# Two steps of a retention stage moved behind their neighbours in the order of ScalarE and TensorE

### Which function is being tuned?

```python
q = jnp.einsum('bld,hde->bhle', query, W_Q)
k = jnp.einsum('bld,hde->bhle', key, W_K)
v = jnp.einsum('bld,hde->bhle', value, W_V)
q = _xpos(q, downscale=False)
k = _xpos(k, downscale=True)
sim = jnp.einsum('bhnd,bhsd->bhns', q, k) * _decay_mask(L, H)[None]
ret = jnp.einsum('bhns,bhsd->bhnd', sim, v)
mu = ret.mean(axis=-1, keepdims=True)
var = ret.var(axis=-1, keepdims=True)
ret = (ret - mu) / jnp.sqrt(var + GN_EPS)
ret = ret.transpose(0, 2, 1, 3).reshape(B, L, D)
gate = jax.nn.silu(query @ g_w.T + g_b)
return ret * gate @ out_w.T + out_b
```

### What was edited?

On TensorE, the transposition of ret_retT is issued behind that of the gated result, not ahead of it, and so behind the signal `turned_in`. On ScalarE, the copy of ret_retT comes behind `put_first` and `put_second`, not ahead of them.

```diff
@@ retention, TensorE's step @@
                     last = nc.tensor.transpose(ps_a[:, T:2 * T], ctx[:, (b + 3) % G, :], c.ident[:])
-                if exists(i, b - 1):
-                    pe.wait_ge(retT_ready, i * G + b)
-                    nc.tensor.matmul(ps_o[:, 2, :], retT[:], c.ident[:], is_transpose=True, start=True, stop=True, skip_group_check=True)\
-                        .then_inc(ret_ready, 1)
                 if exists(i, b - 2):
                     pe.wait_ge(gated_ready, i * G + b - 1)
                     last = nc.tensor.transpose(ps_a[:, 2 * T:3 * T], gated[:, b % 2, :], c.ident[:])
                 if exists(i, b - 2) or exists(i, b + 3):
                     last.then_inc(turned_in, 1)
+                if exists(i, b - 1):
+                    pe.wait_ge(retT_ready, i * G + b)
+                    nc.tensor.matmul(ps_o[:, 2, :], retT[:], c.ident[:], is_transpose=True, start=True, stop=True, skip_group_check=True)\
+                        .then_inc(ret_ready, 1)
@@ retention, ScalarE's step @@
-                if exists(i, b - 1):
-                    act.wait_ge(pv_ready, i * G + b)
-                    nc.scalar.copy(retT[:], ps_o[:, 0, :]).then_inc(retT_ready, 1)
                 if exists(i, b + 2):
                     act.wait_ge(whole_ready, i * G + b + 3)
                     if i == 0 and b == -2:
@@
                     parts.put_first(nc, b % 2, qk[:, b % 2, :])
                     act.wait_ge(parts.rest_ready, i * G + b + 3)
                     parts.put_second(nc, b % 2)
+                if exists(i, b - 1):
+                    act.wait_ge(pv_ready, i * G + b)
+                    nc.scalar.copy(retT[:], ps_o[:, 0, :]).then_inc(retT_ready, 1)
```

### What does the profiler show before the change?

How to read it: one execution, slowest core, us unless ns; L and a number is a source line. 1 busy time by engine, 2 the same in 40 slices (tenths; PEclk the granted TensorE clock), 3 DMA queues, 4 the chain that set the end, 5 groups by cost and what they waited for, 6 DMA issues and landing times. The chain is left out here.

```text
span 2745.6 us, 49176 instructions
## 1 busy us (share of the span) xinstructions
PE 2146.6 (78%) x19467; PEld 1327.8 (48%) x19467; DVE 1933.9 (70%) x3209; ACT 1379.2 (50%) x2013; POOL 1369.9 (50%) x1035
## 2 busy tenths in 40 slices
PE   4888767775377699999889999899999986874703
PEld 1455555553145566666544554545545453553303
DVE  5565456987455456666558888988888885797576
ACT  1444425553255443333276666666667653441496
POOL 3442344665323000000059898898988987664001
PEclk7899888987588899999999999999999998887856
DMA  5332000000433130000022222222222221000001
GB/s 150 81 89 52 2 3 9 10 10 5 94 85 89 29 86 1 1 1 1 9 70 72 76 80 74 68 78 71 82 75 71 77 70 52 16 9 10 0 0 31
DMA packets 130563, 129.49 MB, mean 47 GB/s; under 512 B 21904, under 2 KB 126112, under 8 KB 127136
## 3 DMA queue, kind: packets, MB, share of 16 engines
q1 hardware_dynamic: 122784, 124.77, 15.9%
q10 hardware_dynamic: 7552, 1.58, 0.3%
HBM read 109.73 MB, written 16.58 MB: 46 GB/s over the span
## 5 line engine op out<-in xcount | busy, mean ns | idle before, releaser
L2249 POOL TENSOR_TENSOR mam_h<-mam_h,mam_c_all 128x1024 f32<-128x1024 f32 x256 | 657.5, 2582 | 89.6 <-DVE mam_h L2321 89.6
L2321 DVE TENSOR_TENSOR_SCAN mam_h<-mam_decay,mam_ps_b 128x1024 f32<-128x1024 f32 x256 | 574.4, 2275 | 98.7 <-PE mam_ps_b L1951 93.9
L1951 PEld LDWEIGHTS mam_ps_b<-mam_diag,mam_duT 64*128 64x128 f32 x4096 | 251.6, 190 | 220.0 <-DVE mam_h L2321 128.9
L2141 ACT ACTIVATE mam_decay<-mam_delta,mam_a_neg 128x508 f32<-128x508 f32 x512 | 331.3, 710 | 30.7 <-DVE mam_h L2321 26.4
L1951 PE MATMUL mam_ps_b<-mam_diag,mam_duT 64*128 64x128 f32 x4096 | 297.4, 287 | 55.5 <-DVE mam_h L2321 43.6
L789 DVE TENSOR_REDUCE at_top<-at_ps_s 128x8 f32<-128x1024 f32 x128 | 156.7, 1224 | 205.0 <-PE at_ps_s L512 204.7
L1970 PE MATMUL mam_ps_y<-mam_h,all_ident 64*64 64x512 f32 x2048 | 255.4, 614 | 11.8 <-POOL mam_h L2249 11.8
L1513 ACT ACTIVATE moe_silu<-moe_ps_g 128x512 f32<-128x512 f32 x144 | 85.9, 597 | 226.2 <-PE moe_ps_g L1456 202.9
L651 ACT ACTIVATE at_e<-at_ps_e 128x1024 f32<-128x1024 f32 x128 | 131.0, 1023 | 117.1 <-PE at_ps_e L512 112.6
L1468 PEld LDWEIGHTS moe_ps_d<-moe_w_down,moe_hidden 128*128 128x128 f32 x1152 | 139.8, 192 | 34.0 <-issue 34.0
L183 POOL TENSOR_TENSOR moe_after_rstd<-moe_after_var,all_minus_half 128x4 f32<-128x4 f32 x8 | 8.1, 1016 | 290.3 <-DVE moe_after_var L178 290.3
(11 more groups left out here) (359 smaller groups left out, 4586.4 us busy)
## 6 DMA issues: line engine op xcount, KB each, us to landing
mam_c_all<-mam_c_rows SPq DMA_DIRECT2D x256, 256.0 KB, 3.4
at_rows<-at_split SPq DMA_DIRECT2D x64, 192.0 KB, 2.9
at_q<-at_rows SPq DMA_DIRECT2D x32, 192.0 KB
at_k<-at_rows SPq DMA_DIRECT2D x32, 192.0 KB
at_q<-at_rows SPq DMA_DIRECT2D x32, 128.0 KB
at_k<-at_rows SPq DMA_DIRECT2D x32, 128.0 KB
all_x_all<-in_x SPq DMA_DIRECT2D x8, 256.0 KB, 4.4
at_q<-at_rows SPq DMA_DIRECT2D x32, 64.0 KB
```

What stands on the lines that cost most here:

```text
L1951: last = nc.tensor.matmul(ps_b[:, slot, odd, :, at // 2, x:x + HT], duT[r, d, s % DT, at, :], diag[r, chunk % SLOTS, at, :, :], start=True ...
L2141: last = nc.scalar.activation(decay[:, s % SLOTS, :, n, :, 1:T], src, ACT.Exp, scale=a_neg[:, d, s % DT, st:st + 1])
L2249: nc.gpsimd.tensor_tensor(flat(h[:, slot, :, :, :, :]), flat(h[:, slot, :, :, :, :]), flat(c_all[:, chunk, :, :, :, :]), ALU.mult).then_in ...
L2321: nc.vector.tensor_tensor_scan(row(h[:, s % H_SLOTS, :, :, :, :]), row(decay[:, s % SLOTS, :, :, :, :]), row(ps_b[:, s % 2, :, :, :, :]), ...
```

### What were the times without the change?

| | |
|---|---|
| median of 3 runs | 2753.37 us (2747.62 to 4706.92) |
| the profiled execution | 2747.62 us, span 2745.6 us |
| first and last copy of ret_retT, of 32 | start at 435.2 and 667.0 us |
| granted TensorE clock, whole run | 0.887 |
| busy, whole run | PE 78%, DVE 70%, ACT 50%, POOL 50% |
| busy in 540 to 570 us | PE 21.35, DVE 27.25, ACT 17.09, POOL 18.77 us |

### What happened to the run time?

The edit cost 0.91% of the run time.

The changed kernel took 2774.61 us in the median of 6 runs (2769.92 to 2780.72), the kernel before 2752.48 us over its 6 runs beside them. The ratio is 1.0091, with a 95% interval of 1.0068 to 1.0113. One execution of the kernel before took 4706.92 us; it was a disturbed one and stands outside the ratio, which comes to about 25 us; the medians are 22 us apart.

What follows compares the result with a forecast made beforehand. VectorE was taken to bound the retention stage. 29 steps x 1.0 us of new wait, against 8.4 us of waits for the square that mostly vanish, left about 24 us on about 2750 us: 2774 us, range 2758 to 2786.

Steps and rivals of the forecast that it cites:

- The bound is VectorE: Retention stage: VectorE is busy 27.25 us of 30 and is the engine without room, while TensorE and ScalarE have room.
- One batch takes about 7.5 us: Retention stage: length of one batch's step, about 7.5 us; the steps shown repeat at 6.7 to 7.8 us.
- About 1.0 us of wait in a step: VectorE stops for the turned ret_retT, ready at about 551.3 instead of before 550.32: about 1.0 us in each step.
- 29 steps with casts x 1.0 us = 29 us: Retention stage: 29 of the 32 batches have casts in the same step, each costing VectorE 1.0 us, 29 us together.
- 8.4 us of waits for the square vanish: VectorE's nine waits for the square, 8.4 us, should mostly vanish as ScalarE gets ahead of it.
- The net, 24 us of 2750: Whole kernel: added wait less vanished waits leaves 20 to 29 us, say 24, on about 2750 us, slower by 0.9%.
- The copy just ahead of the ret_inT copy: ScalarE: the copy's extra 0.27 us ahead of the ret_inT copy costs nothing, since the next projection has some slack.
- The forecast's other side: If ScalarE's late casts set the step, each step starts its casts 0.27 us sooner; kernel about 2742 us.

### Why the predicted time was right, and which of its terms were off

The main cause: in the changed kernel the copy of ret_retT stands behind all four casts on ScalarE, VectorE needs the turned result before that copy and its transposition are done, and VectorE is the engine without room in this stage. Its wait ahead of the head sum, the first operation on the turned result, rose from 2.8 to 43.2 us over the stage, and the stage from 276.4 to 304.3 us. With only ScalarE's order changed, the stage took 301.7 us, that is 25.3 of the 27.9 us. With the copy between the two pairs of casts and TensorE's order as before, it took 274.2 us, no longer than before.

- **The bound is VectorE.** Held. It was busy 27.25 us of 30 before and 24.74 after. When two operations that didn't need the late result ran ahead of the wait, with the copy and the transposition left late, the stage fell from 304.3 to 292.3 us.
- **One batch takes about 7.5 us.** A little low, and the sum does not use it. Between the first and the last start of ret_gate_in, 31 steps took 7.8 us each before ((646.4 - 403.7) / 31) and 8.6 us after.
- **About 1.0 us of wait in a step.** Held for the usual step: in 19 of 32 it waited 0.85 to 1.32 us, and 1.00 us in the one at 556.30 us. The forecast added the end of the last cast, a copy, a transposition and hand-overs, and compared it with when VectorE had asked for the result before. The Trainium skill, "Perfetto Trace Analysis", section "Tensor Engine Instruction (MATMUL, LD_WEIGHTS)", says that ScalarE, VectorE and GpSimd are "strict FIFO". The trace agrees: the value product was in PSUM at 552.26 us, yet its copy began at 555.47, behind casts that had themselves waited for GpSimd.
- **29 steps with casts x 1.0 us = 29 us.** This term was too small: the wait grew by 40.4 us. It occurs in all 32 steps, since with TensorE's order changed the result is late even in steps without casts (0.78 us in each of the last two). And in ten of the 32 steps it is near 2 us or more: at 546.92 us VectorE had waited 1.94 us, because ScalarE was still copying kT and computing the gate when qk was ready, and the casts began 0.7 us late. The forecast had taken it that the casts start as soon as VectorE has qk ready, which holds for the step that it read and not for this one.
- **Against it, 8.4 us of waits for the square vanish.** Right in kind, too small: over the whole stage 10.1 us went (10.9 to 0.8), and 1.6 us of the wait ahead of ret_gate_in. In the kernel before, one step where ScalarE ran late had qk ready at 554.95 us and its casts only from 556.55, and VectorE waited 1.22 us for the square; in such steps of the changed kernel it waits ahead of the head sum, so part of the large wait is the old one at a new place.
- **The net, 24 us of 2750.** Both the cost and what it replaces were larger than forecast: 40.4 - 11.7 = 28.7 us of waits, 27.9 us of stage, and 22 us between the medians (25 us by the ratio). That the forecast of 2774 us came within 1 us of the measured 2774.61 us is partly luck, as these misses offset each other.
- **TensorE's clock.** The forecast had no term for it. The granted clock from 450 to 660 us fell from 0.89 to 0.81. With four unneeded matmuls a step it was 0.90, and the stage took 299.1 us, not 304.3: so about 5 of the 27.9 us came back with the clock, and 22.7 us stayed. What those matmuls cost by themselves is not separated. That the late copy needs no lower clock is shown by ScalarE's order alone: 25.3 us at a clock of 0.88.
- **The copy just ahead of the ret_inT copy delays the next projection by nothing that VectorE feels.** Held: VectorE's wait for the projection fell, from 4.5 to 2.9 us.
- **The forecast's other side: ScalarE's casts set the step, start 0.27 us sooner each time, and the kernel gains 8 us.** It did not come: the kernel got slower. With the copy out of the way of the first casts, and early enough for VectorE, the stage was 2.2 us shorter than before.
- **The half on TensorE, the transposition behind that of the gated result.** The forecast didn't price it apart. Alone it made the stage 12.4 us longer, since the transposition can't pass a wait for the gated result that lasted 2.20 us; with the late copy present it adds only 2.6 us (304.3 against 301.7).

### What carries over to other kernels?

Before moving an instruction later on an engine with spare time, compare two moments in one step: when the engines behind it will now have its result, and when the busiest engine asks for it. Spare time on the engine that is moved says nothing about that; what counts is the slack of the result. A move past one wait can be free and a move past the next one can cost a microsecond a step, so look for the wait in which the instruction fits.

When the wait is found, subtract the waits that it replaces: the busiest engine was already stopping elsewhere in some steps, and these stops fold into the new one.

### What did the runs show of the hardware?

TensorE's granted clock changed with the order of the work, at the same matmuls. From 450 to 660 us it was 0.89 before and 0.81 with both orders changed, and four unneeded 128x128 matmuls in each step brought it to 0.90. VectorE's waits alone did not lower it: with only ScalarE's order changed, VectorE waited 39.8 us ahead of the head sum and the clock was 0.88; with only TensorE's order changed it was 0.88 too. Why it fell with both is not shown.

One turn of the q and k parts, 16 matmuls, took 1.06 us in a step at 541.25 us and 1.91 us in the next, at 548.57 us, of the same trace:

```profile
541.25 1.06 PE L1115 MATMUL ret_ps_t<-all_ident_b,ret_parts 128*128 128x128 bf16 x16
...
548.57 1.91 PE L1115 MATMUL ret_ps_t<-all_ident_b,ret_parts 128*128 128x128 bf16 x16
```

The profile gives a granted clock of 1.00 over the first of these two turns and of 0.50 over the second. So a stage's 0.81 is a mean over stretches at either of two levels. The Trainium skill, "TensorE: Matmul & The Clock Gate", section "What's actually happening", gives the two states of this clock as 1.2 and 2.4 GHz. The trace agrees: the slower turn has half the clock and took 1.8 times as long.

The lower level cost little here. In the changed kernel, a step at 581.44 us, whose second transposition took 0.33 us, waited 0.85 us ahead of the head sum; one at 590.81 us, whose transposition took 0.48 us, waited 1.00 us. With ScalarE's order alone changed, the clock was 0.88 and the stage 301.7 us; in the changed kernel it was 0.81 and the stage 304.3 us.
